# Second layer of a graph network: edge weights moved from the gathered rows into one-hots made tile by tile on VectorE

## What was changed

ScalarE no longer scales the gathered rows. VectorE makes, for each tile, one operation that compares the column numbers with the destination of each edge and multiplies by the edge's weight, into one of four buffers EW. TensorE takes the gathered rows in G as they are as its stationary operand, and EW as the moving one. The one-hots for 13 tiles at once (EQ) are gone. VectorE makes three weighted one-hots ahead of the first sum of a group, and then one ahead of each sum, after the registers have been loaded. GpSimd's gathers wait for TensorE's count t_mm in place of gs_ok. The second half of the next group's one-hots on ScalarE (near_square and near_hot with c = 1), which stood among the row scalings, now follows the copy of the weights.

```diff
--- before.py
+++ after.py
@@ -136,9 +136,9 @@
         near = z([2, SC * T], bf16)
         SQ2 = z([HC * T], bf16)
         OH2 = [z([HC * T]) for _ in range(2)]
-        EQ = [z([HC, 128]) for _ in range(2)]
+        lrows = [z([SB * 2, 128]) for _ in range(2)]
         LWd = z([2, SC * SC])
-        Gs = [z([128]) for _ in range(4)]
+        EW = [z([128]) for _ in range(4)]
         LW = z([2, 128])
         mts = [z([3, T], bf16) for _ in range(2)]
         fw, bk, mM, low, lg = (z([T]) for _ in range(5))
@@ -150,8 +150,8 @@
         dens = sb("dens", [128, N // RP])
 
         stg = [sb(f"stg{i}", [128, CH]) for i in range(2)]
-        lrow = [EQ[p].rearrange("p a b -> p (a b)")[0:1, 0:CH] for p in range(2)]
-        lprod = [EQ[p][:, SB:2 * SB, :] for p in range(2)]
+        lrow = [lrows[p].rearrange("p a b -> p (a b)")[0:1, 0:CH] for p in range(2)]
+        lprod = [lrows[p][:, SB:2 * SB, :] for p in range(2)]
         nrm = [OH2[p].rearrange("p (a b) -> p a b", a=HC)[:, 0:SB, :] for p in range(2)]
 
         run = sb("run", [128, 2, SC + 1])
@@ -181,7 +181,7 @@
         ld_put, lw_tr, lw_ok, near_in, lw_in = [sem(f"ld_put{i}") for i in range(2)], sem("lw_tr"), sem("lw_ok"), [sem(f"near_in{i}") for i in range(2)], [sem(f"lw_in{i}") for i in range(2)]
         sq2_a, oh2_ok, z_ld, z_mm, low_ok, lg_ok, sc_ok, last_tr, run_ok, run_tr, cr, dif_ok, exp_ok, ev_tr, ev_ok = (sem(n) for n in (
             "sq2_a", "oh2_ok", "z_ld", "z_mm", "low_ok", "lg_ok", "sc_ok", "last_tr", "run_ok", "run_tr", "cr", "dif_ok", "exp_ok", "ev_tr", "ev_ok"))
-        eq_ok, gs_ok, t_mm, sum_ok = sem("eq_ok"), sem("gs_ok"), sem("t_mm"), sem("sum_ok")
+        ew_ok, t_mm, sum_ok = sem("ew_ok"), sem("t_mm"), sem("sum_ok")
         y_ok, c_mm, mm_ok, ex_ok, ctx_ok, h1_mm, h1_ok, h2_mm, h2_ok, bn_ok = (sem(n) for n in (
             "y_ok", "c_mm", "mm_ok", "ex_ok", "ctx_ok", "h1_mm", "h1_ok", "h2_mm", "h2_ok", "bn_ok"))
         aff_ok, n2_st, n2_tr, n2_add, n2_bn, stat2_ok, sq2_ok, sc2_ok, nm2_ok = (sem(n) for n in (
@@ -483,7 +483,7 @@
             for q in range(PASSES * 2):
                 for j in range(SC):
                     if j % HC == 0:
-                        after(pool, gs_ok, (q - 2) * SC + j + HC)
+                        after(pool, t_mm, (q - 2) * SC + j + HC)
                         after(pool, z_mm, q - 1)
                     gather(G[:, q % 2 * SC + j, :], x1_tab[:, :], q * SC + j).then_inc(rows_landed[q % 2], 16)
 
@@ -619,28 +619,15 @@
                 nc.scalar.activation(exd[0:SC, :], dif[0:SC, :], ACT.Exp).then_inc(exp_ok, 1)
                 act.wait_ge(ev_tr, q + 1)
                 after(act, sum_ok, (q - 1) * SC)
-                after(act, gs_ok, (q - 1) * SC)
+                after(act, ew_ok, (q - 1) * SC)
                 nc.scalar.copy(evr[:, s], bank[7][:, 0:2 * SC].rearrange("p (a t) -> p a t", a=2)).then_inc(ev_ok, 1)
-
-            def scale_rows(q, s, j):
-                t = q * SC + j
-                u = (s * SC + j) % 4
-                if j == 0:
-                    act.wait_ge(ev_ok, q + 1)
-                after(act, t_mm, t - 3)
-                nc.scalar.activation(Gs[u], G[:, s * SC + j, 1:F + 1], ACT.Copy, scale=evr[:, s, 0, j:j + 1]).then_inc(gs_ok, 1)
+                if more:
+                    near_square(q + 1, 1 - s, 1)
+                    near_hot(q + 1, 1 - s, 1)
 
             def second(i, last=False):
                 for s in range(2):
-                    q = i * 2 + s
-                    more = not (last and s == 1)
-                    weights(q, s, more)
-                    for j in range(SC):
-                        scale_rows(q, s, j)
-                        if more and j == SC // 5:
-                            near_square(q + 1, 1 - s, 1)
-                        if more and j == 2 * (SC // 5):
-                            near_hot(q + 1, 1 - s, 1)
+                    weights(i * 2 + s, s, not (last and s == 1))
 
             act.wait_ge(cleared, 3)
             spread_windows(0, 0)
@@ -837,11 +824,9 @@
 
                 t = q * SC + j
                 u = (s * SC + j) % 4
-                pe.wait_ge(gs_ok, t + 1)
-                if j % HC == 0:
-                    pe.wait_ge(eq_ok, 2 * q + j // HC + 1)
+                pe.wait_ge(ew_ok, t + 1)
                 after(pe, sum_ok, t - 3)
-                nc.tensor.matmul(bank[u][:, 0:128], Gs[u], EQ[j // HC][:, j % HC, :], start=True, stop=True).then_inc(t_mm, 1)
+                nc.tensor.matmul(bank[u][:, 0:128], G[:, s * SC + j, 1:F + 1], EW[u], start=True, stop=True).then_inc(t_mm, 1)
 
             def second(i, last=False):
                 for s in range(2):
@@ -1079,11 +1064,14 @@
                 dve.wait_ge(cr, 3 * q + 3)
                 v.tensor_tensor(dif[0:SC, 0:T], lg[0:SC, :], mM[0:SC, :], ALU.subtract).then_inc(dif_ok, 1)
 
-            def columns(q, c):
-
-                after(dve, t_mm, (q - 1) * SC + (c + 1) * HC)
-                v.tensor_tensor(EQ[c], iota_n[:, :].unsqueeze(1).broadcast_to([128, HC, 128]),
-                                relT[:, ds(q * SC + c * HC, HC)].unsqueeze(2).broadcast_to([128, HC, 128]), ALU.is_equal).then_inc(eq_ok, 1)
+            def weigh(q, s, j):
+
+                t = q * SC + j
+                u = (s * SC + j) % 4
+                if j == 0:
+                    dve.wait_ge(ev_ok, q + 1)
+                after(dve, t_mm, t - 3)
+                v.tensor_scalar(EW[u], iota_w, relT[:, ds(t, 1)], evr[:, s, 0, j:j + 1], ALU.is_equal, ALU.mult).then_inc(ew_ok, 1)
 
             def sum_up(q, s, j, at):
 
@@ -1098,13 +1086,14 @@
                 for s in range(2):
                     q = i * 2 + s
                     softmax(i, s)
-                    columns(q, 0)
+                    for j in range(3):
+                        weigh(q, s, j)
                     for j in range(SC):
                         if j % LD == 0:
                             here = bases(mybir.EngineType.DVE, q * SC + j, LD)
+                        if j + 3 < SC:
+                            weigh(q, s, j + 3)
                         sum_up(q, s, j, here)
-                        if j == 1:
-                            columns(q, 1)
 
             dve.wait_ge(ls_ok, STEPS)
             dve.wait_ge(cleared, 2)
```

## What the kernel has to compute

```python
ld = node_feats @ we_dst
ls = node_feats @ we_src
logit = ld[dst] + ls[src] + be
logit = jnp.where(logit >= 0, logit, NEG_SLOPE * logit)
m = jax.ops.segment_max(logit, dst, num_segments=N)
ev = jnp.exp(logit - m[dst])
denom = jax.ops.segment_sum(ev, dst, num_segments=N)
a = ev / denom[dst]
hv = node_feats @ w_proj + b_proj
msg = hv[src] * a[:, None]
c = jax.ops.segment_sum(msg, dst, num_segments=N)
context = jax.nn.elu(c)
...
```

## Baseline

| | |
|---|---|
| time, median of 3 (lowest to highest) | 5776.2 us (5765.2 to 5777.01) |
| the profiled execution: its own time, its span | 5771.94 us, 5770.1 us |
| TensorE busy | 4096.4 us (71%) |
| VectorE busy | 2319.4 us (40%) |
| ScalarE busy | 2075.1 us (36%) |
| GpSimd busy | 3190.0 us (55%) |
| mean granted TensorE clock | 0.716 |

### Its profile

The page is one execution under the profiler, slowest core; times in us unless marked ns, Lnnn a source line. Parts: engine busy times, 40 slices in busy tenths (PEclk is TensorE's granted clock), DMA queues, the critical chain, the costliest instruction groups (busy, mean ns, idle before and its releaser), DMA issues.

```text
span 5770.1 us, 96396 instructions
## 1 busy us (share of the span) xinstructions
PE 4096.4 (71%) x19691; PEld 2765.2 (48%) x19691; DVE 2319.4 (40%) x6315; ACT 2075.1 (36%) x3882; POOL 3190.0 (55%) x3273
## 2 busy tenths in 40 slices
PE   3677777777777777783677777777777777777776
PEld 2566666666666666661333434434333333344342
DVE  2354455454454454464333333333333333333335
ACT  1333333333333333343333333333333333333333
POOL 4666666666666666635555555555555555555540
PEclk8899999999999999996555555555555555555557
DMA  5444444444444444431122221222222222222210
GB/s 127 127 135 133 122 134 133 124 134 133 124 133 125 133 134 129 127 99 62 52 56 55 63 55 55 55 56 56 55 57 56 55 55 56 55 55 56 56 41 23
DMA packets 409332, 503.92 MB, mean 87 GB/s; under 512 B 101159, under 2 KB 330081, under 8 KB 409118
## 3 DMA queue, kind: packets, MB, share of 16 engines
q1 hardware_dynamic: 301598, 284.83, 15.1%
q0 software_dynamic: 104832, 216.49, 14.8%
q10 hardware_dynamic: 2690, 0.73, 0.1%
HBM read 486.41 MB, written 15.26 MB: 87 GB/s over the span
## 4 chain that ended last, share of the span: by engine, by line
PE 33%; another core or an unknown queue 26%; issue 22%; ACT 9%; DVE 3%; SPq 2%; DVEq 2%; ACTq 2%; DMA 1%; POOL 0%; POOLq 0%
PE bank L844 14%; PE bank L809 8%; ACT Z L537 3%; PE bank L744 2%; ACT Z L553 2%; PE bank L743 2%; ACT Z L543 2%; DVE Z L1094 1%; PE bank L750 1%; ACTq L196 1%; PE bank L765 1%; DVEq L241 1%; SPq L380 1%; SPq L284 0%
## 5 line engine op out<-in xcount | busy, mean ns | idle before, releaser
L456 POOL DMA_INDIRECT G<-x_tab,srcT x1612 | 1607.9, 997 | 1312.9 <-ACT Z L631 853.3
L456 POOL DMA_INDIRECT G<-q_tab,srcT x1612 | 1530.0, 949 | 931.7 <-remote 485.7
L844 PE MATMUL bank<-Z 128*128 128x128 f32 x3224 | 1197.2, 487 | 542.8 <-issue 246.7
L844 PEld LDWEIGHTS bank<-Z 128*128 128x128 f32 x3224 | 786.8, 311 | 1100.5 <-issue 733.6
L1094 DVE SCALAR_TENSOR_TENSOR Z<-Z,evr,bank 128x128 f32 x1612 | 560.2, 348 | 1828.8 <-PE bank L844 855.2
L743 PE MATMUL bank<-ident,G 128*128 128x128 f32 x3224 | 705.0, 303 | 657.8 <-ACT Z L543 414.9
L631 ACT ACTIVATE Z<-G,evr 128x128 f32<-128x128 f32 x1612 | 585.0, 395 | 1405.2 <-PE bank L844 735.3
L809 PE MATMUL bank<-Z 128*26 128x128 f32 x3224 | 966.9, 410 | 24.4 <-issue 24.4
L980 DVE TENSOR_TENSOR accT<-accT,bank 128x128 f32 x1612 | 450.1, 279 | 1120.7 <-PE bank L765 670.7
L743 PEld LDWEIGHTS bank<-ident,G 128*128 128x128 f32 x3224 | 526.5, 205 | 731.8 <-issue 702.4
L548 ACT ACTIVATE Z<-bank 128x512 f32<-128x512 f32 x403 | 240.7, 597 | 1491.5 <-remote 1185.4
(11 more groups left out here) (153 smaller groups left out, 2339.0 us busy)
## 6 DMA issues: line engine op xcount, KB each, us to landing
Z<-p_tab SPq DMA_DIRECT2D x1612, 64.0 KB
Z<-meta SPq DMA_DIRECT2D x62, 896.0 KB
Z<-meta SPq DMA_DIRECT2D x62, 832.0 KB
Z<-meta SPq DMA_DIRECT2D x62, 768.0 KB
G<-q_tab,srcT POOLq DMA_INDIRECT x1612
G<-x_tab,srcT POOLq DMA_INDIRECT x1612
Z<-ld_d SPq DMA_DIRECT2D x1612, 0.5 KB
x_tab<-X SPq DMA_DIRECT2D x13, 264.0 KB, 2.1
```

What stands on the lines that cost most here:

```text
L456: return pool.indirect_dma_start(to, None, of, bass.IndirectOffsetOnAxis(ap=srcT[:, t:t + 1], axis=0))
L844: nc.tensor.matmul(bank[u][:, 0:128], Gs[u], EQ[j // HC][:, j % HC, :], start=True, stop=True).then_inc(t_mm, 1)
```

## A guess before measuring

TensorE, at 1.28 us a tile, was taken to set the pace wherever fed; 50 us saved at the second one-hot build against 30 us of added stalls gave -20 us: 5755 us, range 5670 to 5835 us.

## On the chip

The edit cost 4.3% of the run time.

The changed kernel takes 6018.86 us (median of 8 runs, 6008.78 to 6026.39) against 5768.91 us before (8 runs, 5755.31 to 5777.01): a ratio of 1.0431, with a 95% interval of 1.0418 to 1.0444. It is slower by 250 us, all of it in the second layer.

The account below looks back on a forecast made before the run.

Parts of the forecast that it names:

- the new order: After each stall, a sum (0.35 us) and its gap precede the next one-hot: 0.3 to 0.6 us a group, 20 to 35 us.
- TensorE at 1.28 us a tile: Second layer, steady flow: TensorE sets the pace; VectorE needs only 0.8 to 0.9 us a tile, so isn't the limit.
- The delay behind the second one-hot build: In each group the build delays a sum and TensorE idles 0.74 us; removing it saves 62 x 0.8 = 50 us.
- The loading of 13 registers: At a group's start tile 3 waits for VectorE's base registers (3.14 us of idle), mostly hidden by the first sum's late-seen completion.
- the late completions: At a group's start the first sum's completion is seen about 3 us late anyway (ScalarE waits 2.81 us), hiding most register loading.
- The outcome that the prediction named on the other side: Register loading not hidden, tile 3 1 us later: each group pays 1.6 us, gets back 0.8; 5825 us; slower had chance 0.34.
- The mid-group stall: Stall in the middle of a group, said to grow by 0.6 us if the forecast went to the slower side.
- the bad case: The forecast's slower side, 5825 us: tile 3 1 us later and 0.6 us more stall in mid-group; slower had chance 0.34.

## Afterwards

### Why the prediction was wrong

**Main cause.** With the change the completions of a group's first sums reach VectorE later, so its first additions start later, and TensorE waits for those: in both kernels the sum of tile 4 needs the first addition done and the sum of tile 5 the second, as there are four banks for the sums. The second addition of a group starts 8.75 and 9.15 us behind the group's first sum (even and odd groups), where it was 6.30 and 5.64 us: 3.0 us later on average, 62 x 3.0 = 185 of the 247 us that the second layer grew. A further 62 us (31 x 2.0) are lost at the loop's branch, where VectorE stops for 2.88 us in place of 0.29. Smaller terms make up the rest: 20 us for the new order (the one-hot that now stands between the addition and the next sum), 10 us near the end of a group, and 29 us saved. TensorE's idle time in the layer rose from 796 to 1011 us, 215 of the 247 us, and nothing is gained in the steady part, where TensorE's own 1.28 us a tile sets the pace in both kernels. Where the time is lost is read from the traces; why the completions come later was not settled.

**What was right.** TensorE at 1.28 us a tile is the limit in steady flow, and VectorE isn't: the new one-hot took 355 ns beside the addition's 348 ns, and when it caught up, a pair followed the last one after 0.67 us. With 3.8 us of dead VectorE work put back into each group the kernel was 1.3% slower than the one before, not more than the 4.3% of the change, though on another chip. The delay behind the second one-hot build did go: the step from tile 5 to 6 fell from 1.84 and 2.06 us to 1.31 and 1.61 us, about 30 us in all where 50 were put into the sum. The new order, a sum and its gap ahead of the next one-hot, was priced at 0.3 to 0.6 us a group and measured 0.3 us at tile 5. The loading of 13 registers, which the prediction held to be mostly hidden, was: in odd groups, where it ends last, the first addition came only 0.2 us later than before (3.94 against 3.71 us behind the first sum). Tile 3 does come later, 0.87 and 2.77 us behind tile 2 in place of 0.43, but with a shorter VectorE program it came 0.4 and 1.0 us earlier and the first seven tiles took as long (12.38 and 12.37 us). Without gathers, where no completion is late, the loading does show: tile 3 came 2.35 us later in odd groups and 0.43 us in even ones.

**The step that failed: the late completions were taken as a constant.** The prediction said that the first sum's completion is seen about 3 us late anyway, let the loading hide behind that, and put nothing into the sum for a lateness that grows. The 3 us came from one odd group; on average the first addition before stood 5.2 us behind the first sum in even groups and 3.7 us in odd ones. The change made it 7.0 and 3.9 us, and moved the second addition from 6.3 and 5.6 us to 8.8 and 9.2 us. That is the 3.0 us a group that the sum lacked. Two things that the change does to the gathers bear on it: the burst of 13 gathers that is under way when a group starts now has its last gather begin 5.4 and 7.3 us behind that start (4.0 us before), and no one-hot build breaks it any more. With the two builds put back as dead work the second addition came at 5.3 and 4.8 us. The outcome that the prediction named on the other side, 5825 us, had another mechanism (the loading not hidden, tile 3 later, a longer stall in mid-group), and was sized at a fifth of the loss.

**The step that was missing: the loop's length.** Nothing was put down for it. VectorE's loop body grew from 282 to 428 instructions, its stop behind the branch from 0.29 to 2.88 us, the instruction packets from 196 to 342. At 31 turns, 2.0 us of it reach TensorE, 62 us. Cutting the body to 330 instructions did not bring it back, so no run shows the kernel without this stop; the 62 us are read from the trace. By the Trainium skill, Runtime: NRT & Kernel Launch, section Instruction fetch mechanics, a taken branch whose target isn't in the current window of two pages forces a fetch before execution can go on; the trace agrees, with 146 packets more and the stop right behind the branch.

**The mid-group stall did not grow.** The prediction had it as part of the bad case. The ten steps behind tile 15 sum to 17.92 and 18.56 us, against 17.92 and 18.25 us. The stops in them only moved, from tiles 19 and 20 to tiles 22 to 24, with the gathers.

**The clock was taken as given.** The prediction priced every tile at 1.28 us because the clock of the layer was half. A tile takes 0.75 us when the clock is whole. One part of the change, the later release of the gathers, made the kernel before faster by 5.4% (5476 against 5784 us). Its groups then started without a long stop, the whole clock was granted for 512 us of the layer in place of 120, and TensorE's busy time fell by 261 us. The changed kernel contains that edit and got 38 us of full clock, so the gain that the edit has alone does not appear in it. Without gathers the kernel before took 4591 us at a granted clock of 0.86 in the layer and the changed one 5282 us at 0.55, in a single run each. Between the kernel before and the changed one the clock itself moved little (0.52 and 0.51, TensorE's busy time 32 us longer): it is a gain that was missed more than a cost that was paid.

**What stays open.** Why completions are seen late is not settled. The ends of TensorE's records are modelled, so the traces don't tell a sum that ends late from one that is seen late. It hangs on the gathers: without them it is gone, and with two rests in each burst of 13 the kernel before took 5321 us in place of 5781. It isn't their place in time alone: with only the later release, a burst began 7.7 us ahead of a group and the first addition still came 1.1 and 1.3 us behind the first sum. Putting the dead builds back shortened the first seven tiles by 1.6 and 2.8 us; that a build interrupts a burst fits (a gather under way took 2.36 us), but it was not isolated from the chip, which was another one. With rests, loading the registers ahead of the first one-hots made a group 1.17 us shorter, so where completions are less late the loading has a price. More than four banks for the sums, with as many one-hots made ahead, would test whether a late completion need reach TensorE at all; it was not tried.

### What to carry to other kernels

Before an operation is moved to another engine because it is short, look at what the move does around it. Here the busy time of the moved work hardly mattered; what mattered was that the builds went away and the gathers moved, and that the completions of the first sums were then seen 3 us later, in front of a TensorE that has only four sums of slack. A lateness read from one place of a trace is no constant: read it in several groups, and ask what the change does to what it hangs on. Compare the length of a loop's program on each engine before and after. When TensorE runs at half clock, look for the stop at the start of its stretches: the variants without it ran at full clock for 512 to 1229 us of the layer.

### What the runs showed of the hardware

- **With gathers under way, TensorE's completions are seen late.** In the changed kernel, from 8 to 14 us behind the start of a burst of 13 indirect DMAs (1.25 us each), VectorE's addition followed the recorded end of its sum by 7 to 8 us on average; from 22 us on by 0.3 to 0.4 us. Two rests of 1.66 us in each burst were worth 461 us in the kernel before (5781 to 5321 us).
- **Slow register steps of VectorE come with the gathers, but do not make the additions late.** Register steps that take 0.07 us took about 0.70 us: 382 of them in 2300 us of the changed kernel, against 13 before and none without gathers. The changed kernel with a shorter VectorE program had none either, and its additions were 7 to 8 us late in the same stretch.
- **The whole clock lasted only where a group started without a stop.** In the traces with more than two groups whose first seven steps all stayed under 1.7 us, such groups had 7 to 20 us of full clock each on average; groups with a step of 2.5 us or more had 2.2 us or less on average, in every trace. By the length of the first seven tiles, the full clock was 1229 us at 5.1 us, 512 to 591 us at 5.2 to 7.1 us, 249 us at 5.9 and 8.8 us, and 38 to 120 us at 8 us and above. By the Trainium skill, TensorE: Matmul & The Clock Gate, Part 1, the throttled state is the default and activity releases it; the traces agree in so far as the groups with a stop stayed at half clock nearly throughout. A sum's pair of matmuls took 0.49 us at the whole clock and 0.80 us at half.
- **A loop of 282 VectorE instructions turned without a fetch, one of 330 did not.** The stop behind the branch was 0.29 us and 2.90 us, the instruction packets 196 and 341.
- **Chips differ.** The same kernel took 5781 us on one chip and 5925 us on another, with each set of runs within 0.4%.
